# Unit order, output projection order and the token router in a one-core decoder kernel

### Which function is being tuned?

```
x = ln(x + L0_attn(x))         # linear attention:  (x Wt)(x Wp)^T (x Wg), no softmax
x = ln(x + L0_xattn(x, ctx))   # 16 heads of 64:  softmax(q k^T) v, then Wo and a bias
x = ln(x + L0_ffn(x))          # 8 experts on given indices, two for each token
x = ln(x + L1_attn(x))         # gated retention: 16 heads of 16, chunks with a decay
x = ln(x + L1_xattn(x, ctx))   # one head over the 77 context vectors
x = ln(x + L1_ffn(x))          # router: each token to its best of 8 experts
```

### Which lines change?

Five things are edited. In B, score units 2 and 3 stand one after the other, ahead of both halves of the output projection; the value projection of the even batch stands behind the key projections; of the last two fold steps DVE copies one half and ACT the other, and DVE's loop runs over pairs for that. In D, the output projection of the batch before stands ahead of the fourth products on PE, and `add_out` ahead of the fourth `attend` on DVE. The router's constants are made in stage A, by a new class. In G one scan (`tensor_tensor_scan`, with a factor 0 at the first tile of each expert) takes the place of copies, doubling steps and subtraction; the tiles run innermost in `onehot`, so some operations read or write with a step of 64 values; the whole-tile count is the first of the two products. E no longer waits for the last group's two stores; POOL waits for them in H, and there `norm_scale(0)` stands ahead of the second gather.

```
+            router.numbers(nc).then_inc(numbers, 1)
...
+            dve.wait_ge(numbers, 1)
+            router.convert(nc)
...
                 scores(2, 0)
-                if prev:
-                    project_out(b - 1, 0, 0)
                 pe.wait_ge(sub_ready, b * U + 2)
                 scores(3, 0)
                 if prev:
+                    project_out(b - 1, 0, 0)
                     project_out(b - 1, 1, 1)
                 transpose_x(nb, 2)
                 if more:
                     pe.wait_ge(ctxk_ready, j + 2)
                     project_k(0, 3)
-                project_values(nb, 0, 1, (lambda: pe.wait_ge(res_ready, b * 2 - 1)) if prev else nothing,
-                               (lambda: pe.wait_ge(res_ready, b * 2)) if prev else nothing)
-                pe.wait_ge(xT_ready, nb + 1)
-                if more:
+                    pe.wait_ge(xT_ready, nb + 1)
                     project_k(1, 2)
                     pe.wait_ge(k_ready, j * 3 + 4)
                     project_k(2, 3)
+                else:
+                    pe.wait_ge(xT_ready, nb + 1)
+                project_values(nb, 0, 1, (lambda: pe.wait_ge(res_ready, b * 2 - 1)) if prev else nothing,
...
                 scores(2, 1)
-                project_out(b - 1, 0, 0)
                 pe.wait_ge(sub_ready, b * U + 2)
                 scores(3, 1)
                 if more:
+                    pe.wait_ge(oT_ready, b * 2)
                     fold_keys(0, (2, 3))
-                project_out(b - 1, 1, 1)
+                project_out(b - 1, 0, 0)
                 if more:
                     pe.wait_ge(xk_ready, j * NA + 7)
                     fold_keys(1, (2, 3))
+                project_out(b - 1, 1, 1)
+                if more:
+                    pe.wait_ge(xk_ready, j * NA + 8)
+                    fold_keys(2, (2, 3))
                     pe.wait_ge(res_ready, b * 2 - 1)
                     transpose_x(nb, 0)
-                    pe.wait_ge(xk_ready, j * NA + 8)
-                    fold_keys(2, (2, 3))
                     project_values(nb, 1, 0, lambda: pe.wait_ge(res_ready, b * 2), lambda: pe.wait_ge(xT_ready, nb + 1))
...
                     pe.wait_ge(xk_ready, j * NA + 12)
+                    pe.wait_ge(xk_ready2, j * 2 + 4)
...
-                for c in range(2):
+                for c in range(2 if n < NA - 2 else 1):
...
+                if more:
+                    copy_folded(j + 1, 0, (2, 3))
                 exponential(b, 2)
                 if more:
-                    copy_folded(j + 1, 0, (2, 3))
+                    copy_folded(j + 1, 1, (2, 3))
                 exponential(b, 3)
                 if more:
-                    copy_folded(j + 1, 1, (2, 3))
+                    copy_folded(j + 1, 2, (2, 3))
                     copy_x(nb, 0, 0)
-                    copy_folded(j + 1, 2, (2, 3))
...
-            def body(b, first=False, more=True):
+            def copy_folded(j, n, bank):
+                k, g = STEPS[n]
+                ms = GROUPS[g]
+                dve.wait_ge(xk_done, j * NA + (n + 1))
+                nc.vector.tensor_copy(xk[:, :, k].rearrange("p b (m c) s -> p c m b s", c=2)[:, 1, ms[0]:ms[-1] + 1],
+                                      ps_m[:, bank, 0:len(ms) * 2 * S].rearrange("p (m b s) -> p m b s", b=2, s=S)).then_inc(xk_ready2, 1)
+
...
                 normalise(b, 3, first)
+                if j is not None:
+                    copy_folded(j + 1, 4, 1)
+                    copy_folded(j + 1, 5, 3)
...
-            with dve.Fori(1, B - 1) as b:
-                body(b)
+            body(1, 0)
+            with dve.Fori(1, B // 2 - 1) as j:
+                body(j * 2)
+                body(j * 2 + 1, j)
+            body(B - 2)
...
                 exponents(b, 3)
+                if prev:
+                    project_out(b - 1)
                 pe.wait_ge(att_raw, b * U + 3)
                 products(b, 3)
-                if prev:
-                    project_out(b - 1)
                 values(b, 2)
...
                 dve.wait_ge(av_done, b * U + 2)
-                attend(b, 3)
                 if prev:
                     add_out(b - 1)
+                attend(b, 3)
                 copy_state(b)
...
+                late = g == B // GROUP - 1
+                sp.dma_start(x5_d.rearrange("(b t p) d -> p b t d", p=P, t=NT)[:, group], res[:, group])\
+                    .then_inc(x5_late if late else x5_out, 16)
+                sp.dma_start(out.rearrange("b (t p) d -> p b t d", p=P)[:, group], fin_late[:] if late else fin[:, group])\
+                    .then_inc(out_late if late else fin_out, 16)
             for s in (x5_out, fin_out):
-                sp.wait_ge(s, B // GROUP * 16)
+                sp.wait_ge(s, (B // GROUP - 1) * 16)
...
+    def numbers(self, nc):
+        nc.gpsimd.iota(self.no_i[:], [[1, self.n_expert]], base=0, channel_multiplier=0)
+        nc.gpsimd.iota(self.rank_i[:], [[1, self.capacity]], base=0, channel_multiplier=0)
+        nc.gpsimd.iota(self.where_i[:, 0], [[1, self.n_tile]], base=0, channel_multiplier=0)
+        return nc.gpsimd.iota(self.where_i[:, 1], [[0, self.n_tile]], base=1, channel_multiplier=1)
+
+    def convert(self, nc):
+        nc.vector.tensor_copy(self.rank_no[:], self.rank_i[:])
+        nc.vector.tensor_copy(self.where[:], self.where_i[:])
+        nc.vector.tensor_copy(self.no[:], self.no_i[:])
+        nc.vector.tensor_scalar(self.no8[:], self.no_i[:], float(self.n_expert), None, ALU.add)
...
             pool.wait_ge(onehot_ready, 1)
-            pool.wait_ge(parts_ready, 1)
             for k in range(PARTS):
-                nc.gpsimd.tensor_tensor(content[:, :, k * E:(k + 1) * E], onehot[:],
-                                        part[:, k].unsqueeze(2).to_broadcast([P, NTILE, E]), ALU.mult).then_inc(content_ready, 1)
+                if k == 2:
+                    pool.wait_ge(parts_ready, 1)
+                of = where[:, k] if k < 2 else part[:, k - 2]
+                nc.gpsimd.tensor_tensor(content[:, :, k * E:(k + 1) * E], by_tile(onehot),
+                                        of.unsqueeze(2).to_broadcast([P, NTILE, E]), ALU.mult).then_inc(content_ready, 1)
 
...
             pe.wait_ge(onehot_ready, 1)
-            nc.tensor.matmul(ps_in[:], before[:], onehot[:], start=True, stop=True)
-            nc.tensor.matmul(ps_tot[:], ones[:], onehot[:], start=True, stop=True).then_inc(counted, 1)
+            nc.tensor.matmul(flat(ps_tot), ones[:], flat(onehot), start=True, stop=True).then_inc(totals, 1)
+            nc.tensor.matmul(flat(ps_in), before[:], flat(onehot), start=True, stop=True).then_inc(counted, 1)
...
-            dve.wait_ge(consts, 4)
-            nc.vector.tensor_copy(rank_no[:], rank_i[:])
-            nc.vector.tensor_copy(part[:, 0], tile_i[:])
-            nc.vector.tensor_copy(part[:, 1], place_i[:])
-            then(nc.vector.tensor_copy(no[:], no_i[:]))
-            nc.vector.tensor_scalar(no8[:], no[:], float(E), None, ALU.add)
...
+            nc.vector.tensor_tensor(by_tile(onehot), per_expert(no), per_tile(first), ALU.is_equal).then_inc(onehot_ready, 1)
...
+            dve.wait_ge(totals, 1)
+            then(nc.vector.tensor_tensor_scan(flat(run), flat(router.go_on), flat(ps_tot), 0.0, ALU.mult, ALU.add))
             dve.wait_ge(counted, 1)
-            then(nc.vector.tensor_copy(tot[:], ps_tot[:]))
-            then(nc.vector.tensor_copy(run[0][:], tot[:]))
-            k, i = 1, 0
-            while k < NTILE:
-                nc.vector.tensor_copy(run[1 - i][:, 0:k], run[i][:, 0:k])
-                then(nc.vector.tensor_tensor(run[1 - i][:, k:], run[i][:, k:], run[i][:, 0:NTILE - k], ALU.add))
-                k, i = 2 * k, 1 - i
-            then(nc.vector.tensor_tensor(offset[:], run[i][:], tot[:], ALU.subtract))
-            then(nc.vector.tensor_tensor(ahead[:], ps_in[:], offset[:], ALU.add))
+            then(nc.vector.tensor_tensor(ahead[:], ps_in[:], run[:], ALU.add))
             then(nc.vector.tensor_tensor(ahead[:], ahead[:], onehot[:], ALU.mult))
-            then(nc.vector.tensor_reduce(rank[:], ahead[:], AX.X, ALU.add))
+            then(nc.vector.tensor_reduce(rank[:], by_tile(ahead), AX.X, ALU.add))
...
+            pool.wait_ge(x5_late, 16)
             gather(0, 0, 0)
+            norm_scale(0, EPS)
             gather(1, 1, 1)
-            norm_scale(0, EPS)
+            pool.wait_ge(out_late, 16)
```

More of the change, by code:

```diff
@@ L1908, in x5_apply @@
                 for t in range(NT):
[L1909 removed]
+                    to = fin_late[:, b - (B - GROUP), t] if isinstance(b, int) and b >= B - GROUP else fin[:, b, t]
+                    nc.scalar.activation(to, res[:, b, t], ACT.Identity, scale=scale_n[:, 1, t:t + 1], bias=minus[:, 1, t:t + 1])
                 for t in range(NT):
@@ L2518, in prefetch_experts @@
                 load_experts(sp, wi, wo, w_in, wi_d, wo_d, e, e)
```

(4 more changed lines are left out.)

100 lines of the change are left out of this document (58 added, 42 removed).

### Where does the old version spend its time?

How to read it: one execution, slowest core, us unless ns; L and a number is a source line. 1 busy time by engine, 2 the same in 40 slices (tenths; PEclk the granted TensorE clock), 3 DMA queues, 4 the chain that set the end, 5 groups by cost and what they waited for, 6 DMA issues and landing times. The chain is left out here.

```text
span 2499.8 us, 54452 instructions
## 1 busy us (share of the span) xinstructions
PE 2243.4 (90%) x20392; PEld 1513.5 (61%) x20392; DVE 1546.3 (62%) x3346; ACT 1134.1 (45%) x2429; POOL 877.8 (35%) x1263
## 2 busy tenths in 40 slices
PE   8989999999999997979999999999999699549996
PEld 6656666666666664546666666666666577426664
DVE  2367777777777774746666666666666477562222
ACT  3333333433334331246666666666666177502220
POOL 1100101101011010025665665665665377522442
PEclk9999999999999998989999999999999699859998
DMA  4200000000000001210000000000000023312330
GB/s 150 63 2 2 0 0 0 0 0 0 0 0 0 0 1 35 81 41 1 0 0 0 0 0 0 0 0 0 0 0 1 1 67 101 120 63 84 101 107 25
DMA packets 53287, 65.33 MB, mean 26 GB/s; under 512 B 6257, under 2 KB 46150, under 8 KB 53240
## 3 DMA queue, kind: packets, MB, share of 16 engines
q1 hardware_dynamic: 50168, 56.60, 7.1%
q0 software_dynamic: 3072, 8.07, 1.0%
HBM read 44.01 MB, written 20.97 MB: 26 GB/s over the span
## 5 line engine op out<-in xcount | busy, mean ns | idle before, releaser
L387 PE MATMUL B_ps_s<-B_xk,B_xT 128*32 128x308 f32 x4096 | 284.9, 424 | 12.8 <-ACT B_xk L522 12.8
L408 PE MATMUL B_ps_m<-B_wo,B_oT 128*128 128x256 f32 x1024 | 239.6, 388 | 2.1 <-ACT B_oT L541 2.1
L1531 DVE TENSOR_TENSOR D_att<-D_ps_s,D_dexp 128x1024 f32<-128x1024 f32 x128 | 154.5, 1207 | 131.7 <-ACT D_dexp L1349 122.2
L1101 POOL TENSOR_SCALAR_AFFINE_SELECT D_att<-D_att 128x1024 f32<-128x1024 f32 x128 | 140.0, 1094 | 259.5 <-DVE D_att L1531 259.5
L509 ACT ACTIVATE B_prob<-B_prob 128x616 f32<-128x616 f32 x128 | 92.9, 726 | 300.4 <-DVE B_prob L620 300.4
L408 PEld LDWEIGHTS B_ps_m<-B_wo,B_oT 128*128 128x128 f32 x1024 | 191.0, 191 | 51.9 <-ACT B_oT L541 18.2
L387 PEld LDWEIGHTS B_ps_s<-B_xk,B_xT 128*32 128x32 f32 x4096 | 124.7, 109 | 148.1 <-issue 26.0
L303 POOL TENSOR_TENSOR B_veps<-B_mv,eps 128x2 f32<-128x2 f32 x32 | 6.2, 194 | 536.9 <-DVE B_mv L602 536.9
L618 DVE TENSOR_REDUCE B_mx<-B_ps_s 128x8 f32<-128x616 f32 x128 | 101.1, 790 | 151.2 <-PE B_ps_s L387 151.2
L1109 POOL TENSOR_TENSOR D_orms<-D_oms,D_half 128x32 f32<-128x32 f32 x32 | 174.0, 5439 | 2.7
L1200 PE MATMUL D_ps_s<-D_q2T,D_kT 32*128 32x256 f32 x1024 | 146.8, 403 | 6.7 <-DVE D_att L1531 3.6
(11 more groups left out here) (316 smaller groups left out, 4932.3 us busy)
## 6 DMA issues: line engine op xcount, KB each, us to landing
res<-in_x SPq DMA_DIRECT2D x16, 512.0 KB, 3.5
x_d<-res SPq DMA_DIRECT2D x8, 1024.0 KB, 4.5
out<-E_fin SPq DMA_DIRECT2D x8, 1024.0 KB, 7.1
wi<-in_L_ffn_wi SPq DMA_DIRECT2D x8, 1024.0 KB, 5.0
wo<-in_L_ffn_wo SPq DMA_DIRECT2D x8, 1024.0 KB, 7.5
C_wgu<-in_L_ffn_gate_up SPq DMA_DIRECT2D x8, 512.0 KB, 3.6
C_wdn<-in_L_ffn_down_proj SPq DMA_DIRECT2D x8, 256.0 KB, 2.7
B_wqT<-in_L_xattn_WqT SPq DMA_DIRECT2D x1, 1024.0 KB, 11.9
```

The lines of the kernel that those rows point to most:

```text
L387: last = nc.tensor.matmul(ps_s[u % 2][q * G:(q + 1) * G, g, 0:HQ * S], xT[:, par, k, (2 * u + g) * G:(2 * u + g + 1) * G], xk[:, par, k].r ...
L408: last = nc.tensor.matmul(ps_m[:, bank, 0:D], oT[:, m, t * P:(t + 1) * P], wo[:, m], start=m == 0, stop=m == MT - 1)
L1101: nc.gpsimd.affine_select(out=att[:, n % 2], in_=att[:, n % 2], compare_op=ALU.is_ge, fill=0.0, base=0, pattern=[[0, HT], [1, P]], channel ...
L1531: nc.vector.tensor_tensor(att[:, n % 2].rearrange("p h i -> p (h i)"), ps_s[:].rearrange("p a n -> p (a n)"), dexp[:, n % 2], ALU.mult).th ...
```

### How long did it take before?

| | |
|---|---|
| runs, median (lowest to highest) | 2503.39 us (2500.59 to 2504.18) |
| the profiled execution's own time | 2501.62 us |
| its span, first to last instruction | 2499.8 us |
| mean granted TensorE clock | 0.961 |
| busy PE / DVE / ACT / POOL | 2243.4 (90%) / 1546.3 (62%) / 1134.1 (45%) / 877.8 (35%) us |
| stage B, 117.20 to 976.30 | 859.10 us, PE busy 797.19 |
| stage D, 1076.80 to 1974.30 | 897.50 us, PE busy 828.71 |
| stage E, 1974.30 to 2182.30 | 208.00 us, PE busy 169.75 |
| stage G, 2182.30 to 2225.10 | 42.80 us, PE busy 19.06, DVE busy 38.85 |
| stage H, 2225.10 to 2499.80 | 274.70 us, PE busy 231.72 |

### Did it help?

New time over old: 0.9754, so faster.

The changed kernel takes 2440.68 us (median of four, 2439.43 to 2441.61) against 2502.13 for the kernel before (four runs, 2500.59 to 2504.18): ratio 0.9754, 95% interval 0.9742 to 0.9766. The forecast, 2437 in 2418 to 2460, holds the time, and the profiled execution's span fell by 60.2 us where the terms made 65.7. But two of the terms were far off, in opposite directions.

| stage | before | after | difference | the forecast's terms |
|---|---|---|---|---|
| A | 115.5 | 116.1 | +0.6 | 0 |
| B | 859.2 | 816.9 | -42.3 | -28 |
| C | 100.4 | 101.6 | +1.2 | - |
| D | 898.7 | 895.6 | -3.1 | -18 |
| E | 206.8 | 201.0 | -5.8 | -6.5 |

What follows compares the result with a forecast made beforehand. PE, busy for 90% of the span, was taken as the bound, so mostly its waits could be won. Terms -28 - 18 - 6.5 - 3 - 7.8 - 2.4 = -65.7 gave 2437 us, range 2418 to 2460.

Steps and rivals of the forecast that it cites:

- B's waits: Stage B: PE's waits in even and odd batches shrink or go; -28 us, from -38 to +7.
- the margin of zero: B, even batch: value projection would start about 362.3, `add_out` end at 362.26, so the 1.16 wait is just covered.
- the sum's own terms, 0.5 - 0.2 + 0.4: B, odd batch: transposes' wait gone, value projection's possible wait, scores' wait cut by DVE's copy; put at 0.75 a pair.
- the second rival: Stage D returns nothing, because its longer DVE chain and any further POOL lateness eat the 0.60; 2455 us, chance 0.12.
- one wait of 0.5 on the masked products: Stage D, sign of being right: `state_update`'s wait gone, about 0.5 us of waiting ahead of `values(3)` instead.
- PE gets 0.60 of the 1.13 back: Stage D: `state_update` 1.13 us earlier, but `values(3)` held by later `causal`; 0.60 in each of 30 batches, -18 us.
- The constants: Router's iotas and conversions move from G to A, where POOL and DVE wait for `x`; -3 us, +1 to -3.3.
- the bound with 1.3: G: if the first multiplication is slowed in the cast's place, 1.3 us of the constants' gain is lost again.
- E's wait: E to G: 7.0 us of waiting for the last two stores goes, less half a microsecond for the switch; -6.5 us.
- The scan's term: G: the scan runs beside the second product, three operations follow, so the rank is earlier; -7.8 us, -4 to -8.8.
- The Trainium skill's rule that spoke against the layout: G: POOL's reads with a large step take half as long again, 6.40 becoming 9.6; matches wait about 1 us.
- as the term says: H: `norm_scale(0)` ahead of the second gather starts when its input is ready; -2.4 us, from 0 to -2.4.

Runs made afterwards that it cites:

- POOL silent: The changed kernel, but POOL begins the five products of the router's content only when the ranks are known: 2444.31 us in one execution.
- `qd` ahead: The changed kernel, but POOL makes the next batch's `qd` ahead of the fourth `causal`, and PE's transposes wait for it alone: 2425.55 us, ratio 0.9680.

### Why was the prediction right, and where it was not?

**B's waits: right.** The even batch's 1.16 was hidden, with the margin of zero that the forecast named: `add_out`'s first half ends at 351.52, and the value projection starts at 351.57. The odd batch gives 0.48 and 0.25 of waits, where 0.75 stood in the sum. That it fits is in part luck: the sum's own terms, 0.5 - 0.2 + 0.4, make 0.7; the 0.2 was never lost, and the 0.4 came as 0.24.

The failing step is one that was never written down: PE's work was taken to last as long in any order. It does not. Per even batch 0.30 come from units and projections that stand together and 0.19 from the value projection's place; the odd batch's 0.97 hold 0.24 that no wait explains, of which 0.14 are again units 2 and 3 together (4.28 where they took 4.42). Over the pairs that is some 11 us of the 14 missing, about 2 of them the part by which an idle gap reads too small. The others are mostly in the stage's beginning and end (41.6 and 16.0 us to the first and from the last `values`, 43.6 and 16.9 before), and most of this goes with the granted clock and not with the change: it is 0.84 and 0.80 there in the changed kernel, 0.80 and 0.75 before.

**D: near the second rival, at nearly its full price.** All the forecast's times up to `values(3)` came out (1.13 and 0.60), though the idle time that was to be one wait of 0.5 on the masked products is one of 0.27 and another of 0.28, on the state that DVE copies behind `attend`. What failed is the step "PE gets 0.60 of the 1.13 back": it stopped at `values(3)`, and did not ask what stands behind `causal` on POOL. There stand `qd` and `kd`, and the next batch begins with them. The rival had POOL late too, but in `causal` and not behind it. With `qd` moved and waited for by itself, the loop is 0.60 shorter, the forecast's own size. What the changed order keeps is 0.07 a batch; why the transposes' 0.15 shrink to it on the way to the next products was not followed further.

**G and E.** The constants cost their 3.3 and nothing in their place (the first multiplication took 0.69, so the bound with 1.3 fell away); E's wait went but for 0.54. The scan's term was 7.8, and 6.3 came. What took the rest was not in the sum: POOL, now free to begin at the one-hots, holds up DVE's conversion (1.06) and multiplication (0.69). With POOL silent the rank is known 12.4 us after DVE's first operation, 8.0 less than the 20.4 of before: the whole term. The scan is no pass of 0.69 but takes 1.21, 1.75 times as long; this costs nothing by itself, for with POOL silent it ends at 2142.06, ahead of the second product's result, for which DVE then waits 0.30. The Trainium skill's half throughput ("DVE: opcode table, instruction layouts, handler registers and perf-mode slots", section "Datapath and trigger behaviour") put the scan at an estimated 1.4, and the trace lies nearer to that than to 0.69.

POOL's products with the step of 64 values got longer, but not by half. The five of the kernel before take 6.40, but only its first two are short; the other three, with DVE's operations beside them, take 1.25 to 1.58 each:

```profile
2194.06 2.10 POOL L2109 TENSOR_TENSOR G_content<-G_onehot,G_part 128x512 bf16<-128x512 f32 x2 [9.06 <-DVE G_part L2183]
```

The first two of the changed kernel take 2.63, with DVE at work beside them: a quarter more, and at most that by the step. The first placement still comes 0.50 after the first match, as before, so the content holds nothing up. The Trainium skill's rule that spoke against the layout ("GPSIMD Engine Reference", section "Performance pitfalls for Q7 kernels": half as long again for reads with a large step) is at most right in kind here: it asks for twice as much.

**H.** The first rows' normalised tile came 2.4 us earlier in the stage (11.83 against 14.23 from its start), as the term says; 1.1 arrived. PE's first hidden product came 2.2 sooner (17.0 us into the stage, not 19.3), but the clock rose from 0.50 to 1.00 only 0.6 sooner (at 22.1, not 22.7), so 1.6 us more of the products ran at half the clock, and PE's busy time in H grew by 0.8.

**C and A** are 1.2 and 0.6 longer, with one edit in A and none in C. C's difference goes with the clock: in C's second 10 us it is granted at 0.61, against 0.83 before; in three of the experiments, none with an edit there, C is 100.5 to 100.6 long, in the others 101.4 to 101.7. A's 0.6 is no price of the constants either, as far as can be seen: the changed A ends between 116.9 and 118.1 in the experiments, at 117.2 in the kernel before. The changed D, too, lasts from 891.8 to 896.1 us in runs with the same code, so what its order returns is to be read from the loop, 0.07 in each of 30 batches, and not from the stage's 3.1.

So the total was right in part by luck: B's surplus of 14 and D's lack of 15 cancelled.

### What carries over to other kernels?

When a wait is moved off the path, follow every engine's list past the instruction that comes later, round the loop to its next start: the next thing on that engine is what will be late, and moving that one may be the rest of the gain. Count on PE also the places where one kind of product follows another; bringing equal ones together is worth time that no list of waits shows, and it stays in the wait as long as one stands behind it. Where the loop repeats to 0.02 us, read a small edit from the loop's period, not from the total: the beginnings and ends of the stages carry the granted clock, which can differ between programs where nothing was edited.

### What did the runs show that was not expected?

- A change of PE from one kind of product to another has a price, though no wait shows it. In B it is 0.14 us behind a score unit, 0.20 behind a half of the output projection that scores follow, 0.12 behind the value projection that keys follow; 0.30 in the loop for the two that the units' order adds or saves.
- POOL's products of 128 x 512 slow a DVE conversion of 64 values from 0.20 to 1.26 and a multiplication of 512 from 0.69 to 1.38.
- The same code can last 4 us longer in another program: B's loop is equal in the changed kernel and with `qd` ahead (22.48 and 26.93), yet the stage is 816.9 and 821.0 long; the difference is in the parts ahead of the loop and behind it (1.4 and 1.1) and in one batch after it (24.05 in place of 22.46). The difference goes with the granted clock, which is 0.80 and 0.74 in the parts ahead of the loop and behind it, against 0.84 and 0.80 in the changed kernel; and that one batch reads, in the changed kernel and then with `qd` ahead,

```profile
878.18:900.64 22.46, 20.25 (x288) 13.93 (x284) 19.79 (x36) 6.20 (x10) 2.31 (x4) 1.00 0.01 1
```

```profile
878.76:902.81 24.05, 21.83 (x288) 14.10 (x284) 19.80 (x36) 6.31 (x10) 2.31 (x4) 0.93 0.01 1
```

The clock is the third number from the end. Both stretches hold the same 288 products and the same wait of 2.2 us for `add_out`; behind that wait the value projection takes 2.79 in the second and 1.50 in the first. Why the lower clock is granted in the one program and not in the other stays open.
